# Cross-attention with a routed mixture of experts: the last routing in one piece, the shared units as a loop

**Profiler page.** One profiled execution on the slowest core, in us unless ns is written; L12 is line 12 of the kernel. 1 busy time (PEld: TensorE's weight loads), 2 busy tenths in 40 slices (PEclk: granted clock), 3 DMA queues, 4 the chain that ended last, 5 costly groups with the idle time before them and its releaser, 6 DMA issues.

```text
span 468.6 us, 11133 instructions
## 1 busy us (share of the span) xinstructions
PE 368.7 (79%) x2923; PEld 271.7 (58%) x2924; DVE 305.6 (65%) x1040; ACT 220.6 (47%) x651; POOL 230.8 (49%) x284
## 2 busy tenths in 40 slices
PE   0788978988888517563698999999999899997830
PEld 0566656766656304341475778777787677874620
DVE  4478888868886855340343667776776677763686
ACT  2466766546464233220363455555555455554510
POOL 2567764688888887357000244444445344553000
PEclk9998786555565555695698899999999999999965
DMA  8713131223333332164200344443444344412994
GB/s 290 220 48 93 49 92 48 73 97 111 119 130 111 111 122 101 64 214 177 65 0 1 98 124 131 131 135 110 137 133 122 96 141 140 130 55 57 344 351 145
DMA packets 40323, 57.62 MB, mean 123 GB/s; under 512 B 5296, under 2 KB 32179, under 8 KB 40294
## 3 DMA queue, kind: packets, MB, share of 16 engines
q1 hardware_dynamic: 33382, 39.43, 27.7%
q0 software_dynamic: 6912, 17.84, 10.7%
HBM read 34.82 MB, written 24.53 MB: 127 GB/s over the span
## 4 chain that ended last, share of the span: by engine, by line
PE 46%; POOL 16%; DVE 13%; issue 10%; another core or an unknown queue 6%; DMA 5%; ACT 2%; SPq 1%; DVEq 0%; POOLq 0%; ACTq 0%
PE bank L696 18%; PE bank L708 14%; POOL slot_rows L1342 6%; PE bank L702 5%; DVE x_all L1269 4%; PE bank L779 4%; DMA x_all<-x_dram 2%; POOL r L1324 2%; POOL v L1322 2%; DMA w<-ranked 2%; POOL x_all L1304 1%; POOL trs L1316 1%; POOL rows_all L1332 1%; PE bank L578 1%
## 5 line engine op out<-in xcount | busy, mean ns | idle before, releaser
L1369 POOL DMA_INDIRECT ranked<-ctx_all,idx x80 | 78.7, 984 | 127.2 <-ACT ctx_all L562 103.4
L708 PE MATMUL bank<-w,hT 88*128 (+1 forms) x672 | 95.6, 280 | 6.4 <-issue 4.3
L696 PE MATMUL bank<-w,ctx_all 128*128 x480 | 86.6, 318 | 0.3 <-DVE ctx_all L1254 0.3
L1342 POOL DMA_INDIRECT slot_rows<-rows_all,slot_k x64 | 65.3, 1021 | 27.4 <-issue 16.7
L708 PEld LDWEIGHTS bank<-w,hT 88*128 88x128 f16 x672 | 64.8, 100 | 22.7 <-issue 7.2
L518 ACT ACTIVATE silu<-bank 128x176 f32<-128x176 f32 x112 | 35.4, 316 | 87.4 <-PE bank L696 60.1
L1131 DVE SCALAR_TENSOR_TENSOR hid<-bank,silu 128x176 f32<-128x176 f32 x112 | 38.1, 340 | 57.3 <-ACT silu L518 53.4
L702 PE MATMUL bank<-hal,hh 128*88 128x128 f16 x448 | 46.6, 228 | 25.7 <-DVE hh L1135 15.5
L702 PEld LDWEIGHTS bank<-hal,hh 128*88 128x88 f16 x448 | 36.4, 124 | 39.8 <-DVE hh L1135 21.0
L523 ACT ACTIVATE hh<-hid 128x176 f16<-128x176 f32 x112 | 39.0, 348 | 36.4 <-issue 24.4
L696 PEld LDWEIGHTS bank<-w,ctx_all 128*128 128x128 f16 x480 | 44.2, 99 | 17.8 <-issue 0.5
(11 more groups left out here) (139 smaller groups left out, 626.2 us busy)
## 6 DMA issues: line engine op xcount, KB each, us to landing
ctx_all<-slot_rows SPq DMA_DIRECT2D x80, 144.0 KB, 2.1
w<-ranked SPq DMA_DIRECT2D x16, 512.0 KB, 8.6
wst<-w_dram SPq DMA_DIRECT2D x18, 352.0 KB
wst<-w_dram SPq DMA_DIRECT2D x18, 176.0 KB
slot_rows<-pad_rows SPq DMA_DIRECT2D x17, 144.0 KB
x_all<-x_dram SPq DMA_DIRECT2D x4, 512.0 KB, 8.0
out_dram<-x_all SPq DMA_DIRECT2D x4, 512.0 KB, 3.7
ctx_all<-ctx_dram SPq DMA_DIRECT2D x1, 1536.0 KB, 10.9
```

Source lines behind the costliest of these rows:

```text
L696: i = mm(U[j][:, 0:UP1], xt(2 * part + k), w[:, span(wcol + (2 * wpart + k) * UP1, UP1)], start=k == 0 and (wpart, part) == (0, 0), stop=k ...
L708: i = mm(y[:, 0:T], hT[:, j, (2 * part + k) * P:(2 * part + k + 1) * P], w[0:FC, span(wcol + W13 + (2 * wpart + k) * T, T)], start=start a ...
L1342: G.indirect_dma_start(scatter_rows, bass.IndirectOffsetOnAxis(ap=slot_k[:, b * TOPK + k:b * TOPK + k + 1], axis=0), rows32[:, b * ROW32:( ...
L1369: G.indirect_dma_start(ranked, bass.IndirectOffsetOnAxis(ap=idx[:, m:m + 1], axis=0), y_sb[:, m, :], None, bounds_check=TOPK * TOKENS - 1, ...
```

**Timings so far.**

| quantity | before |
|---|---|
| median of 3 runs | 471.66 us (471.45 to 474.05) |
| profiled execution: time, span | 470.42 us, 468.6 us |
| mean granted clock of TensorE | 0.808 |
| busy, PE / DVE / ACT / POOL | 368.7 / 305.6 / 220.6 / 230.8 us |
| chain that ended last, by engine | PE 46%, POOL 16%, DVE 13%, issue 10%, another core or an unknown queue 6% |
| instruction queues q8 and q14 | 13 packets, 0.21 MB and 16 packets, 0.13 MB |

**Reference program.**

```python
x = x + xattn(layernorm(x), ctx_2048, ...)     # x: (16, 128, 256) f32
x = x + ffn(layernorm(x), ...)

def ffn(x, Wg, W1, W3, W2, Ws1, Ws3, Ws2):     # 2048 tokens of 256
    scores = softmax(xt @ Wg.T)                # 16 experts in 4 groups
    gidx = top_k(scores.reshape(T, 4, 4).max(-1), 2)[1]
    topi = top_k(masked_to(gidx, scores), 4)[1]          # 4 experts for each token
    h = silu(einsum('td,eid->eti', xt, W1)) * einsum('td,eid->eti', xt, W3)
    y = einsum('etd,te->td', einsum('eti,edi->etd', h, W2), combine(scores, topi))
    z = silu(xt @ Ws1.T) * (xt @ Ws3.T) @ Ws2.T          # shared experts, inner size 352
    return y + z
```

**Modification.**

`S_UNROLL` goes, and `shared_units` gets 1 in its place: one tile (two units) is written out ahead of the loop, tiles 1 to 10 are the loop, and the drain step is as before. All of the vector engine's steps of the last routing, the counts and the table now stand, in one piece, ahead of unit 0, and so do the tensor engine's `count` and `transpose_table`. In that piece the one-hot ranks and slots come before the token weights and destinations. `tile_table`, which copies the table for the other engines, comes last in it.

```diff
--- before.py
+++ after.py
@@ -274,7 +274,6 @@
 
         STEPS = B + 5
         B1 = 11
-        S_UNROLL = 5
         POOL_LAG = 11
         AFTER_COUNT = 5
 
@@ -295,7 +294,7 @@
             for s in range(B, STEPS):
                 step(s, s % 4)
             between("R", 0)
-            shared_units(eng, shared_step, 0, B1, S_UNROLL, between)
+            shared_units(eng, shared_step, 0, B1, 1, between)
 
         def shared_units(eng, shared_step, first, last, unroll, between):
 
@@ -739,9 +738,8 @@
                 i.then_inc(S["tab_mm"], 1)
 
             def between(stage, n):
-                if stage == "S" and n == 4:
+                if stage == "R":
                     count(B - Q)
-                if stage == "S" and n == 7:
                     transpose_table()
 
             pipeline(pe, step, sstep, between)
@@ -1182,51 +1180,41 @@
                 elif stage == "R":
                     route_max(b0)
                     route_less_max(b0)
-                elif n == 0:
                     route_sum(b0)
                     route_recip(b0)
                     route_score(b0)
                     group_max(b0)
                     group_compare(b0)
-                elif n == 1:
                     group_equal(b0)
                     group_before(b0)
                     group_rank(b0)
                     group_choose(b0)
                     mask_mult(b0)
-                elif n == 2:
                     mask_add(b0)
                     top_values(b0)
                     top_four(b0)
                     top_replace(b0)
-                elif n == 3:
                     chosen_diff(b0)
                     chosen(b0)
                     rank_scan(b0)
                     rank_mask(b0)
-                    token_weights(b0)
-                elif n == 4:
-                    destinations(b0)
                     rank_one_hot(b0)
                     slots(b0)
-                    count_tokens()
-                elif n == 5:
                     slots_by_rank(b0)
+                    token_weights(b0)
+                    destinations(b0)
                     slots_sum(b0)
                     slots_out(b0)
-                elif n == 6:
+                    count_tokens()
                     count_tiles()
                     tile_expert()
                     tile_row()
-                elif n == 8:
                     tile_table()
 
             def sstep(b, u, first, last):
                 n = 2 * b + u
                 if shared(n, 0, first, last):
                     hidden(SH, n, u)
-                if isinstance(b, int) and first == 0:
-                    between("S", n)
                 if shared(n, 0, first, last):
                     hidden_low(SH, n, u, SH["hlo_ready"], 1)
                 if u == 1 and shared(n, 2, first, last):
```

**Predicted.** TensorE's shared units end the stretch: table near 196 us, 22 units taking 43.6 us, plus 7 us, end at 246 us, 8 us before 254.1. So 471.7 - 8 = about 464 us, 455 to 473 in eight of ten cases.

**Outcome.** Change in run time: +0.63%.

| quantity | before | after |
|---|---|---|
| median | 472.61 us (15 runs) | 475.69 us (15 runs) |
| ratio, after to before | | 1.0063, 95% interval 1.0041 to 1.0084 |
| profiled execution: span | 468.6 us | 474.3 us |

The change made the kernel about 3 us slower; 8 us faster was forecast, and 475.69 us lies outside the range. Two lines of the page of after: each engine has as many instructions as before (DVE x1040, PE x2923), and their busy times are nearly the same.

A forecast was written before the change was run, and what follows sets the result against it.

The forecast's parts named there:

- the stretch: From the last routing's first vector step, at 178.61 us, to the last shared matmuls, at 254.1 us; forecast to end 8 us earlier.
- what lies behind these units: The expert tiles after the last shared units, which wait for TensorE; the prediction said they keep their time.
- reading the unnamed waits as code being loaded: Waits in the stretch, one of 14.05 us, put down to written-out code loading beside the scatters; the change takes most away.
- TensorE's cold start and the loop's code: At the start of the shared units: 7 us added for cold TensorE and loop code arriving while the last scatters run.
- 22 units of 1.98 us: Shared units on TensorE after the table: 16 matmuls each at a clock of 0.92, 43.6 us, to about 239 us.
- The routing in one piece: Ahead of the units: about 40 steps, two TensorE round trips and one short code wait, 17 us, table near 196 us.
- The other side: Loop or routing code waits until the scatters drain, near 213 us; units end near 258 us, about 475 us; slower 0.19.

**Why the prediction was wrong.**

**The main cause.** GpSimd issues the last 16 scatters back to back, one every 1.26 us, and for most of that train, until about 3 us behind its end, the shared units hardly move (before the change one gate falls into it, after the change one). The change left the train whole and only moved it. With these scatters spaced out, one for each unit, and nothing else altered in the changed kernel, it took 455.8 us, ratio to before 0.9677 (0.9629 to 0.9725), instead of 475.69 us (1.0063). With the 16 padding stores delayed instead it stayed at 474.75 us (1.0083), so these are not the cause.

**What the change then did.** It left more units behind the stall. In the two profiled executions: before, seven units had their gate ahead of the train, one got through early in it, and unit 8's gate came when the stall ended, 46.8 us from the routing's start. After, the stall ends sooner, 37.9 us from the routing's start, a gain of 8.9 us, but then only unit 0 has its gate. The rest takes 261.3 - 219.5 = 41.8 us instead of 254.1 - 225.4 = 28.7 us, a loss of 13.1 us for seven more units. 13.1 - 8.9 = 4.2 us, which is the 79.8 - 75.5 = 4.3 us by which the stretch grew. The medians differ by 3.1 us; what lies behind these units kept its time, as the prediction had it (468.6 - 254.1 = 214.5 us before, 474.3 - 261.3 = 213.0 us after).

**The step that failed: reading the unnamed waits as code being loaded.** The prediction saw a wait of 14.05 us without a releaser, put it down to written-out code coming in beside the scatters, and so let the loop remove most of it. The runs showed the scatter train in its place. In the kernel before, with its written-out units as they were and only the 16 scatters spaced, no unnamed wait above 2.0 us was left behind 196 us, and the kernel took 459.01 us. With the routing's move kept and ten units written out again the kernel took 474.19 us (ratio 1.0059, against 1.0063 with the loop): the loop gave nothing that shows. With the same train moved into the middle of the running loop the stall moved there, and the kernel took 473.51 us. No packet of an instruction queue landed from 178 to 220 us in the changed kernel, over the waits of its first two gates, nor from 206 to 258 us in the kernel with the train moved, over its stall. The Trainium skill, "Runtime: NRT & Kernel Launch", section "Instruction fetch mechanics", says that a taken branch to code outside the loaded window costs a fetch. No run here shows such a fetch holding an engine up: the waits of 14.05 us before and 10.2 us after are gone once the scatters are spaced.

**The term that was mis-sized.** For TensorE's cold start and the loop's code the prediction added 7 us to 22 units of 1.98 us (43.6 us), 50.6 us in all. From the first up product at 200.8 us to the end at 261.3 us the units took 60.5 us, so 16.9 us stood where 7 us were put. With the scatters spaced they took 242.8 - 198.6 = 44.2 us: the pace of the units was judged well, and the 16.3 us between the two are the train's.

**The routing in one piece** was put at 17 us to the table; it took 201.04 - 181.54 = 19.5 us. 4.25 us of that is a wait of the slots for a count that TensorE had ended by the trace. It falls into the scatters of tiles 8 to 11, which were still running, back to back; that these caused it is likely but not shown, since no run spaced them.

**The other side** was named nearly to the microsecond, 475 us with units that wait until the scatters drain. Its time came true, and so did units that stand still until the drain; its reason, code that waits, did not. At 0.19 for slower it was held too unlikely, though the trace of before already showed a stall that ended 3 us behind the train.

**What stays open.** How the train holds up the other engines isn't shown by any view here. The ends of matmuls are modelled in the trace, so it doesn't tell either whether a product itself came late or only the word that it was done. Whether the old or the new order is better once the train is spaced is not settled either: the kernel before with spaced scatters took 459.01 us, ratio 0.9716 (0.9675 to 0.9757), against 0.9677 (0.9629 to 0.9725).

**What to carry to other kernels.**

A wait without a named releaser is worth dating against everything that runs beside it, engine by engine, before it is given a cause: here it ended 3 us behind the last scatter in both orders. Shortening or reordering the work that suffers from a stall does not pay while its source stays whole; look for what can be spread, such as scatters whose rows are wanted only when the units are done, 46 us behind the last scatter in the changed kernel. To tell "new code" from "a busy neighbour", move the neighbour into a loop that is already running.

**What the runs showed of the hardware.**

Sixteen indirect DMAs from GpSimd at 1.26 us apiece held up work that has no data in common with them: TensorE's products counted as ended at 204.5 us while the second gate that waits for them, ScalarE idle for the last 10.2 us of it, started at 219.5 us, and SyncE needed 27.34 us to issue 16 stores that took it 10.50 us without the train. By the trace's records, five of SyncE's seven register moves between 197 and 216 us took 0.69 to 0.73 us each; with the scatters spaced none between 196 and 207 us took more than 0.04 us. So the train held up even steps that read no tensor. With one scatter every 1.8 us or so gates followed their products within a microsecond. The stall doesn't begin with the first scatter: with the train moved into the middle of the loop some four or five passed before the units stopped.
